# Two whole fills of an idle tile behind every third gather group of a graph layer, and fewer waits on TensorE

## The chip, the core and the metric

The kernel runs on one core of a Trainium2 chip. The metric is the device time of one execution in microseconds (us), the median of three runs. The engines are called as in the profile: PE is TensorE's matmuls and PEld its weight loads, DVE is VectorE, ACT is ScalarE, POOL is GpSimd, SP is SyncE; a name with q behind it is that engine's sequencer or DMA queue.

## The reference

Two graph convolutions with ReLU over 12,500 nodes and 200,000 edges, a residual add, and then a mixture of eight small experts (top 2) on each node, again with a residual. All of it is float32, 256 columns wide.

```python
def _gcn_conv(x, src, dst, ew, W, b, n):
    xW = x @ W
    deg = segment_sum(ew, dst, n) + 1.0
    dinv = where(deg > 0, rsqrt(deg), 0.0)
    norm = dinv[src] * ew * dinv[dst]
    agg = segment_sum(norm[:, None] * xW[src], dst, n)
    return agg + (dinv * dinv)[:, None] * xW + b

h1 = relu(_gcn_conv(layernorm(x), src, dst, ew, W1, b1, n))
h2 = relu(_gcn_conv(h1, src, dst, ew, W2, b2, n))
x = x + h2
tokens = layernorm(x)
for e in range(8):
    h = gelu(tokens @ w1[e] + b1[e])
    out = out + combine[:, e:e + 1] * (h @ w2[e] + b2[e])
return x + out
```

## The kernel before, in words

A first stage of some 425 us loads the edges, works out degrees and norms, and writes the scaled rows of `x` to a table in DRAM (`ytab[0]`). Then come two layers with the same skeleton; the code calls them `l == 0` and `l == 1`, and this text layer 1 and layer 2.

The edges, sorted by destination, are cut into 392 groups (`NG`) of 512, a group into four tiles of 128 edges (`GT`). Four groups make one of 98 turns (`NI`). For each group:

- POOL issues four indirect DMAs (line 461), here called gathers; each fetches 128 rows of 1 KB from the table into the tile `msg`, which has room for five groups (`MR`). Before the first gather of a group POOL waits on `s_part` until PE is done with the group five places earlier. This loop over `n` is written out, so POOL's program is one long list.
- DVE writes four selection matrices into `sel` (line 1047, `selection`), four groups ahead.
- PE multiplies `msg` by `sel` (line 736, `products`: 16 matmuls) into a PSUM bank, which is `part`, `psH` or `psY` in layer 1 and `part` in layer 2. DVE adds the bank into `accbuf` (line 1055).

In layer 1 PE takes two groups at a time: ahead of an even group, function `group` waits for the gathers of both. Between pairs PE does the dense product of the turn before (line 672, `sums`, behind ACT's copy `aggS`), and the transposes of its result (line 680, `turn_y2`); DVE makes `lin` and the next table's rows, SP stores them to `ytab[1]`, ACT copies the transposes back into `accbuf` (line 527, `back`, counted by `s_y2C`). Layer 2 does the same sums from `ytab[1]` and, in between, the experts of the turn before (lines 721 and 730), with ACT's gelu writing the tile `hS` (line 553). Nothing reads or writes `hS` before layer 2. POOL starts layer 2 when all of layer 1's rows are stored.

The order on each engine is the order in the program, and the engines meet only at semaphores.

Of the kernel before, what the change touches and what calls it, by code (L numbers as in the profile page):

```python
# [19 lines left out]
GT = GE // P  # L20
R = 4
MR = 5
NI = 98
NG = NI * R
# [21 lines left out]
def build(nc, x, src, dst, ew, gw1, gb1, gw2, gb2, rw, ew1, eb1, ew2, eb2, out):  # L46
    ctx = ExitStack()

    def sb(name, shape, dt=F32):
        return ctx.enter_context(nc.sbuf_tensor(name, shape, dt))  # L50
# [4 lines left out]
    def sem(name):  # L55
        return ctx.enter_context(nc.semaphore(name))
# [113 lines left out]
    hS = sb("hS", [P, 2, KD, P])  # L170
# [9 lines left out]
    def sums_of(l, n):  # L180
        return wide[n % len(wide)] if l == 0 else part[n % 2]
# [5 lines left out]
    def hold(eng):  # L187

        eng.sem_inc(held[eng], 1)
# [38 lines left out]
    s_msg = [sem(f"s_msg{r}") for r in range(MR)]  # L228
    s_sel = sem("s_sel")
    s_part = sem("s_part")  # L230
    s_added = sem("s_added")
# [10 lines left out]
    s_linD = [sem(f"s_linD{l}") for l in range(2)]  # L242
    s_y2 = sem("s_y2")
    s_y2T = sem("s_y2T")
    s_y2C = sem("s_y2C")
# [19 lines left out]
    s_y = sem("s_y")  # L265
    s_yadd = sem("s_yadd")
    s_out = sem("s_out")

    block = ctx.enter_context(nc.Block())

    def words(eng, ap, n, low, high, why="they were worked out of node numbers below N, within these bounds"):
        _, v = nc.values_load_multi_w_load_instructions(ap, engines=[eng.engine], min_val=low, max_val=high,  # L272
                                                        skip_runtime_bounds_check_because=why)
        return v[0:n]

    def general(eng):

        return words(eng, tgeneral[0:1, 0:1], 1, 0, 1)[0]
# [7 lines left out]
    def slot_word(eng, t, k):  # L286
        low, high = {C1: (PAD, DUMMY), E1: (0, NB + 1), C2: (PAD, DUMMY), E2: (0, NB + 1), ROW: (0, N - P)}[t]
        return words(eng, tslot[0:1, t, k - 1:k], 1, low, high)[0]
# [8 lines left out]
    def late(eng, l, body):  # L297

        def places(n):
            if isinstance(n, int) and n == 0 and l == 1:  # L300
                return dict(col=PAD + N - P, entry=DTOP, row=N - P)
            c = n * -P + (NB - 1) * P
            return dict(col=c + PAD, entry=n * -1 + (NB - 1), row=c)

        for n in range(2):
            body(Slot(NI + 1 + n, (NI + 1 + n) % 2, **places(n)))
        with eng.Fori(1, NB // 2) as j:
            for u in range(2):
                body(Slot(j * 2 + (NI + 1 + u), (NI + 1 + u) % 2, pair=j + (NI // 2 + 1), **places(j * 2 + u)))

    def wait(eng, s, count):
        if not isinstance(count, int):
            eng.wait_ge(s, count)
        elif count > 0:
            eng.wait_ge(s, count)

    def stand(eng, slot):
        if not isinstance(slot.k, int):
            hold(eng)
# [104 lines left out]
    @block.gpsimd  # L424
    def _(pool):
        pool.memset(ident[:, :], 0.0).then_inc(s_const, 1)
        pool.iota(iota[:, :], [[1, P]], base=0, channel_multiplier=0, allow_small_or_imprecise_dtypes=True).then_inc(s_const, 1)
        pool.wait_ge(s_const, 2)
        pool.affine_select(out=ident[:, :], in_=ident[:, :], compare_op=ALU.not_equal, fill=1.0, base=0,
                           pattern=[[-1, P]], channel_multiplier=1).then_inc(s_const, 1)  # L430

        pool.wait_ge(s_digits, 1)
        with pool.If(general(pool) > 0):
            with pool.Fori(0, NT // (2 * DT)) as j:
                for h in range(2):
                    pool.wait_ge(s_hieq, j * 2 + h + 1)
                    hold(pool)
                    pool.tensor_tensor(onehi[:, h, :, :], onehi[:, h, :, :],
                                       ewT[:, bass.ds((j * 2 + h) * DT, DT)].unsqueeze(2).broadcast_to([P, DT, NB]), ALU.mult)\
                        .then_inc(s_onehi, 1)  # L440
        with pool.Else():
            with pool.Fori(0, NI // 2) as j:
                for h in range(2):
                    pool.wait_ge(s_wheq, j * 2 + h + 1)
                    hold(pool)
                    pool.tensor_tensor(whi[:, h, :, :], whi[:, h, :, :],  # L446
                                       ewT[:, bass.ds((j * 2 + h) * R * GT, R * GT)].unsqueeze(2).broadcast_to([P, R * GT, HI]),
                                       ALU.mult).then_inc(s_whi, 1)
        for l in range(2):
            if l == 0:  # L450
                for k in range(XS):
                    pool.wait_ge(s_y1out[k], NB // XS * 16)
                pool.wait_ge(s_y1C, NB + XS)
            else:
                pool.wait_ge(s_y2out, NI * 16)
            for n in range(NG):
                q, g = l * NG + n, NG - 1 - n
                r = q % MR
                wait(pool, s_part, q - MR + 1)
                for j in range(GT):  # L460
                    pool.indirect_dma_start(msg[:, r * GT + j, :], None, ytab[l], bass.IndirectOffsetOnAxis(  # L461
                        ap=srcT[:, g * GT + j:g * GT + j + 1].bitcast(U32), axis=0)).then_inc(s_msg[r], 16)
            with pool.If(general(pool) > 0):
                pool.wait_ge(s_part, (l + 1) * NG)
                with pool.Fori(0, NG) as g:
                    pool.wait_ge(s_xidx[l], g * 16 + 16)
                    hold(pool)
                    for j in range(GT):
                        pool.indirect_dma_start(msg[:, j, :], None, ytab[l], bass.IndirectOffsetOnAxis(
                            ap=xidx[:, j:j + 1].bitcast(U32), axis=0)).then_inc(s_xmsg[l], 16)  # L470
                if l == 0:
                    pool.wait_ge(s_y2out, (NI + NB) * 16)

    @block.scalar
    def _(act):
# [93 lines left out]
        for k in range(1, NI + 1):  # L569
            s = Slot(k, k % 2, col=slot_word(act, C1, k))  # L570
# [3 lines left out]
        with act.If(general(act) > 0):  # L574
            act.wait_ge(s_xdone[0], 1)
            late(act, 0, late0)
        last = None
        for k in range(1, NI + 2):
            s = Slot(k, k % 2, col=slot_word(act, C2, k)) if k <= NI else None
# [22 lines left out]
    def _(pe):  # L602
# [32 lines left out]
        with pe.Else():  # L635

            with pe.Fori(0, NI // 2) as j:
                for h in range(2):
# [3 lines left out]
                    for r in range(R):  # L642
                        for k in range(GT):
                            m = pe.matmul(part[h][0:LO, r * HI:(r + 1) * HI], wlo[:, h, r * GT + k, :], whi[:, h, r * GT + k, :],  # L644
                                          start=(k == 0), stop=(k == GT - 1))
# [18 lines left out]

        def sums(l, s, biases_behind=1):
            pe.wait_ge(s_agg[l], s.k)
            wait(pe, s_linD[l], s.k - 1)
            if l == 1:
                wait(pe, s_bias, s.k - biases_behind)
            stand(pe, s)  # L670
            for k in range(KD):
                m = pe.matmul(ps_lin, aggS[:, k, :], gw[l][:, k, :], start=(k == 0), stop=(k == KD - 1))  # L672
            m.then_inc(s_lin[l], 1)

        def turn_y2(s):
            pe.wait_ge(s_y2, s.k)
            wait(pe, s_y2C, s.k - 1)
            stand(pe, s)
            for k in range(KD):
                t = pe.transpose(psT[:, k * P:(k + 1) * P], yS[s.u][:, k * P:(k + 1) * P], ident[:, :])  # L680
            t.then_inc(s_y2T, 1)
# [51 lines left out]
        def products(slot, tile0, sel0):  # L733
            for h in range(KD):
                for j in range(GT):
                    m = pe.matmul(slot[:, h * W:(h + 1) * W], msg[:, tile0 + j, h * P:(h + 1) * P], sel[:, sel0 + j, :],  # L736
                                  start=(j == 0), stop=(j == GT - 1))
            return m

        def group(l, n):  # L740
            q, r = l * NG + n, n % R
            m = q % MR
            if l == 0 and n % 2 == 0:

                pe.wait_ge(s_msg[(q + 1) % MR], ((q + 1) // MR + 1) * (16 * GT))
            pe.wait_ge(s_msg[m], (q // MR + 1) * (16 * GT))

            pe.wait_ge(s_sel, q + 1)
            if l == 1:
                pe.wait_ge(s_added, q - 1)  # L750
            products(sums_of(l, n), m * GT, r * GT).then_inc(s_part, 1)

        def further(l):
# [11 lines left out]
        def late0(s):  # L765
            sums(0, s)
            turn_y2(s)
# [13 lines left out]
        for i in range(NI):  # L781
            s = Slot(i, i % 2) if i else None
# [6 lines left out]
            if s:  # L789
                turn_y2(s)  # L790
        sums(0, Slot(NI, NI % 2))
        turn_y2(Slot(NI, NI % 2))
        with pe.If(general(pe) > 0):
            further(0)
# [5 lines left out]
        for i in range(NI + 2):  # L800
            s = Slot(i, i % 2) if 0 < i <= NI else None
# [511 lines left out]
```

## Time and profile before

| | us |
|---|---|
| median of 3 runs | 4755.88 (4752.65 to 4756.05) |
| the profiled execution | 4752.82 |
| its span, first to last instruction | 4751.0 |
| busy: PE, POOL, DVE, ACT | 3764.2, 3024.1, 2312.9, 724.9 |

The profiled execution is one run among others. Its time has 1.82 us outside its span. Busy time says how long an engine had something in work, over the whole span; the two layers have different limits, so the views below are taken by stretch.

### The profile page before, as it was taken

Reading aid. Unit: us, or ns where it says so; the run is one execution under the profiler, and the core shown is the slowest. Engines: PE = TensorE matmul, PEld = TensorE weight load, DVE = VectorE, ACT = ScalarE, POOL = GpSimd, SP = SyncE. Lnnn points to the kernel's source line nnn. Section 1 sums busy time; section 2 is a strip of 40 time slices with the busy share of each in tenths; the row PEclk is TensorE's granted clock in tenths of the full one; section 3 lists DMA queues with packets and bytes.
Section 4 is the critical chain, followed back from the end, with each engine's and each line's share of the span. In section 5 each row is a group of like instructions: output and inputs, shape, how many; then the busy total and the mean of one; then the engine's idle time right before and its main releaser. Section 6 shows DMA issues by size and latency. Waiting matters only on the chain.

```text
span 4751.0 us, 82233 instructions
## 1 busy us (share of the span) xinstructions
PE 3764.2 (79%) x27222; PEld 3515.3 (74%) x27223; DVE 2312.9 (49%) x8827; ACT 724.9 (15%) x2277; POOL 3024.1 (64%) x3241
## 2 busy tenths in 40 slices
PE   3444666666666666666679999999999999999999
PEld 3423665666656656665679999999999999999998
DVE  6742223333232333332346666666666666666665
ACT  1011000000000000000012222222222222222222
POOL 0103777777777777777766666666666666666663
PEclk9999777777777777777779999999999999999999
DMA  3245333333333333333333333333333333333331
GB/s 99 61 122 150 112 112 112 112 111 111 112 111 112 112 112 112 112 112 112 112 103 107 102 101 102 101 102 102 102 101 102 102 101 101 102 101 102 101 101 56
DMA packets 243540, 500.40 MB, mean 105 GB/s; under 512 B 61452, under 2 KB 141655, under 8 KB 243178
## 3 DMA queue, kind: packets, MB, share of 16 engines
q0 software_dynamic: 150528, 411.24, 30.8%
q1 hardware_dynamic: 87210, 79.56, 5.3%
q10 hardware_dynamic: 5440, 5.01, 0.4%
q8 instruction: 199, 3.26, 0.3%
q14 instruction: 163, 1.34, 0.1%
HBM read 456.90 MB, written 38.67 MB: 104 GB/s over the span
## 4 chain that ended last, share of the span: by engine, by line
PE 50%; POOL 30%; issue 12%; DVE 3%; DMA 2%; DVEq 1%; SPq 1%; ACT 0%; POOLq 0%; ACTq 0%
POOL msg L461 30%; PE part L736 15%; PE psY L730 15%; PE psH L721 15%; PE psG L672 2%; DMA msg<-ytab,srcT 1%; PE psG L712 1%; DVE accbuf L989 1%; DVEq L272 1%; PE psT L697 1%; DVE msg L1037 0%; PE psY L736 0%; PE psT L689 0%; SPq L350 0%; PE psH L736 0%
## 5 line engine op out<-in xcount | busy, mean ns | idle before, releaser
L461 POOL DMA_INDIRECT msg<-ytab,srcT x3136 | 2988.5, 953 | 1434.1 <-issue 1051.0
L736 PE MATMUL part<-sel,msg 128*128 128x96 f32 x8384 | 1145.7, 298 | 260.8 <-DMA msg<-ytab,srcT 260.7
L736 PEld LDWEIGHTS part<-sel,msg 128*128 128x128 f32 x8384 | 1119.3, 215 | 288.4 <-DMA msg<-ytab,srcT 256.0
L721 PEld LDWEIGHTS psH<-tokS,w_s 128*128 128x128 f32 x6272 | 808.2, 192 | 35.4
L730 PE MATMUL psY<-w_s,hS 128*128 128x256 f32 x3136 | 829.2, 387 | 0.0
L1047 DVE TENSOR_SCALAR sel<-iota,relT,ewT 128x96 f32<-128x96 f32 x3136 | 827.8, 341 | 2.5 <-ACT accbuf L514 1.6
L721 PE MATMUL psH<-tokS,w_s 128*128 128x128 f32 x6272 | 810.8, 275 | 0.0
L553 ACT ACTIVATE hS<-psH,b_s 128x128 f32<-128x128 f32 x1568 | 489.9, 363 | 1586.0 <-PE psH L721 1585.8
L1055 DVE TENSOR_TENSOR accbuf<-accbuf,part 128x192 f32 x524 | 185.7, 354 | 1065.4 <-PE part L736 1065.2
L730 PEld LDWEIGHTS psY<-w_s,hS 128*128 128x128 f32 x3136 | 542.7, 191 | 78.2 <-issue 32.5
L736 PE MATMUL psH<-sel,msg 128*128 128x96 f32 x2080 | 387.3, 373 | 240.7 <-DMA msg<-ytab,srcT 240.7
L736 PEld LDWEIGHTS psH<-sel,msg 128*128 128x128 f32 x2080 | 376.4, 284 | 261.4 <-DMA msg<-ytab,srcT 261.4
L736 PE MATMUL psY<-sel,msg 128*128 128x96 f32 x2080 | 382.7, 370 | 228.8 <-DMA msg<-ytab,srcT 228.8
L736 PEld LDWEIGHTS psY<-sel,msg 128*128 128x128 f32 x2080 | 371.9, 282 | 249.5 <-DMA msg<-ytab,srcT 249.5
L527 ACT ACTIVATE accbuf<-psT 128x256 f32 x98 | 37.5, 383 | 1848.6 <-PE psT L680 1848.6
L1175 DVE SCALAR_TENSOR_TENSOR mix<-psY,comb,mix 128x256 f32<-128x256 f32 x588 | 282.6, 481 | 53.7 <-PE psY L730 32.2
L1055 DVE TENSOR_TENSOR accbuf<-accbuf,psH 128x192 f32 x130 | 46.1, 354 | 465.3 <-PE psH L736 465.3
L1055 DVE TENSOR_TENSOR accbuf<-accbuf,psY 128x192 f32 x130 | 46.1, 354 | 449.2 <-PE psY L736 449.2
L672 PE MATMUL psG<-gw,aggS 128*128 128x256 f32 x784 | 205.3, 384 | 1.1 <-ACT aggS L522 1.1
L644 PE MATMUL part<-sel 128*16 128x6 f32 x3136 | 97.7, 173 | 124.9 <-POOL sel L446 124.9
L644 PEld LDWEIGHTS part<-sel 128*16 128x16 f32 x3136 | 91.5, 103 | 131.1 <-issue 131.1
L446 POOL TENSOR_TENSOR sel<-sel,ewT 128x96 f32<-128x96 f32 x98 | 34.7, 354 | 232.1 <-DVE sel L942 232.0
(167 smaller groups left out, 1947.0 us busy)
## 6 DMA issues: line engine op xcount, KB each, us to landing
msg<-ytab,srcT POOLq DMA_INDIRECT x3136
msg<-in_x SPq DMA_DIRECT2D x194, 128.0 KB, 2.1
ytab<-xS SPq DMA_DIRECT2D x99, 128.0 KB, 1.9
ytab<-msg SPq DMA_DIRECT2D x98, 128.0 KB, 1.7
xS<-in_x SPq DMA_DIRECT2D x98, 128.0 KB
out<-res SPq DMA_DIRECT2D x98, 128.0 KB
w_s<-in_L_ffn_w ACTq DMA_DIRECT2D x2, 2048.0 KB
accbuf<-in_dst SPq DMA_DIRECT2D x1, 588.0 KB
```

The costliest lines, as they stand in the source:

```text
L272: _, v = nc.values_load_multi_w_load_instructions(ap, engines=[eng.engine], min_val=low, max_val=high, skip_runtime_bounds_check_because=why)
L461: pool.indirect_dma_start(msg[:, r * GT + j, :], None, ytab[l], bass.IndirectOffsetOnAxis(ap=srcT[:, g * GT + j:g * GT + j + 1].bitcast(U3 ...
L553: g = act.activation(hS[:, e % 2, m, :], psH[e % 2][:, m * P:(m + 1) * P], ACT.Gelu, bias=b1_s[:, e, m:m + 1])
L644: m = pe.matmul(part[h][0:LO, r * HI:(r + 1) * HI], wlo[:, h, r * GT + k, :], whi[:, h, r * GT + k, :], start=(k == 0), stop=(k == GT - 1))
L672: m = pe.matmul(ps_lin, aggS[:, k, :], gw[l][:, k, :], start=(k == 0), stop=(k == KD - 1))
L697: m = pe.matmul(ps_lg, tokS[s.u][:, k, :], rwT[:, k, :], start=(k == 0), stop=(k == KD - 1))
L721: mm = pe.matmul(psH[e % 2][:, m * P:(m + 1) * P], w1_s[:, e, k, m * P:(m + 1) * P], tokS[s.u][:, k, :], start=(k == 0), stop=(k == KD - 1))
L730: mm = pe.matmul(psY[e % 2][:, 0:D], hS[:, e % 2, m, :], w2_s[:, e, m, :], start=(m == 0), stop=(m == KD - 1))
L736: m = pe.matmul(slot[:, h * W:(h + 1) * W], msg[:, tile0 + j, h * P:(h + 1) * P], sel[:, sel0 + j, :], start=(j == 0), stop=(j == GT - 1))
L1047: t = v.tensor_scalar(sel[:, r * GT + j, :], iota[:, 0:W], relT[:, g * GT + j:g * GT + j + 1], ewT[:, g * GT + j:g * GT + j + 1], ALU.is_e ...
L1055: v.tensor_tensor(to, to, sums_of(q // NG, q % NG)[:, 0:KD * W].rearrange("p (k w) -> p k w", k=KD), ALU.add).then_inc(s_added, 1)
L1175: v.scalar_tensor_tensor((mix if e < NEXP - 1 else res[s.u])[:, :], psY[e % 2][:, 0:D], comb[s.u][:, e:e + 1], (mix if e else front[s.u])[ ...
```

## The change

POOL fills the whole of `hS` (128 partitions by 512 words) with zeros, twice, behind the gathers of every third group of layer 1: 130 times, 260 fills. Each fill waits on the count of the fills before it (`s_rest`). ACT waits for all 260 before its layer 2. On PE, in layer 1, the odd group of a pair has no wait of its own any more and the even one waits for the selections of both; `sums` in layer 1 no longer waits for `s_linD` and `turn_y2` no longer for `s_y2C`. In layer 2 PE's waits stand as before, in another order of the lines.

```diff
+    s_rest = sem("s_rest")
...
                 for j in range(GT):
                     pool.indirect_dma_start(msg[:, r * GT + j, :], None, ytab[l], bass.IndirectOffsetOnAxis(
                         ap=srcT[:, g * GT + j:g * GT + j + 1].bitcast(U32), axis=0)).then_inc(s_msg[r], 16)
+                if l == 0 and n % 3 == 2:
+
+                    for u in range(2):
+                        wait(pool, s_rest, n // 3 * 2 + u)
+                        pool.memset(hS[:, :, :, :], 0.0).then_inc(s_rest, 1)
...
+        act.wait_ge(s_rest, NG // 3 * 2)
         last = None
...
         def sums(l, s, biases_behind=1):
             pe.wait_ge(s_agg[l], s.k)
-            wait(pe, s_linD[l], s.k - 1)
             if l == 1:
+
+                wait(pe, s_linD[l], s.k - 1)
                 wait(pe, s_bias, s.k - biases_behind)
...
         def turn_y2(s):
+
             pe.wait_ge(s_y2, s.k)
-            wait(pe, s_y2C, s.k - 1)
...
-            if l == 0 and n % 2 == 0:
+            if l == 1:
+                pe.wait_ge(s_msg[m], (q // MR + 1) * (16 * GT))
+                pe.wait_ge(s_sel, q + 1)
+                pe.wait_ge(s_added, q - 1)
+            elif n % 2 == 0:
 
                 pe.wait_ge(s_msg[(q + 1) % MR], ((q + 1) // MR + 1) * (16 * GT))
-            pe.wait_ge(s_msg[m], (q // MR + 1) * (16 * GT))
-
-            pe.wait_ge(s_sel, q + 1)
-            if l == 1:
-                pe.wait_ge(s_added, q - 1)
+                pe.wait_ge(s_msg[m], (q // MR + 1) * (16 * GT))
+
+                pe.wait_ge(s_sel, q + 2)
             products(sums_of(l, n), m * GT, r * GT).then_inc(s_part, 1)
```

On POOL, the start of layer 1 before: a row is a line of the kernel, what it does, and how often in a row; `s_part` is PE's count of finished groups.

```order
L461 DMA msg<-ytab0,srcT 128x256 [waits s_y1out4,s_y1out5,s_y1out3,s_y1out6,s_y1out2,s_y1C,s_y1out1,s_y1out0]
L461 DMA msg<-ytab0,srcT 128x256 x19
L461 DMA msg<-ytab0,srcT 128x256 [waits s_part]
L461 DMA msg<-ytab0,srcT 128x256 x3
L461 DMA msg<-ytab0,srcT 128x256 [waits s_part]
```

The same place of POOL in the changed kernel, where the gather is line 462 and the fill line 468.

```order
L462 DMA msg<-ytab0,srcT 128x256 x11
L468 MEMSET hS 128x512
L468 MEMSET hS 128x512 [waits s_rest]
L462 DMA msg<-ytab0,srcT 128x256 x8
L462 DMA msg<-ytab0,srcT 128x256 [waits s_part]
L462 DMA msg<-ytab0,srcT 128x256 x3
L468 MEMSET hS 128x512 [waits s_rest] x2
L462 DMA msg<-ytab0,srcT 128x256 [waits s_part]
```

No gather is moved past another; two fills stand between the twelfth gather and the next, and so on after every twelve.

On PE, two pairs of groups in layer 1 before, with the dense product (line 672) and the transposes (line 680) between them.

```order
L736 MATMUL psH0<-sel,msg 128x96 [waits s_sel,s_msg3,s_msg4]
L736 MATMUL psH0<-sel,msg 128x96 x7
L736 MATMUL psH1<-sel,msg 128x96 [waits s_sel,s_msg4]
L736 MATMUL psH1<-sel,msg 128x96 x7
L672 MATMUL psG<-gw0,aggS 128x256 [waits s_linD0,s_agg0]
L672 MATMUL psG<-gw0,aggS 128x256
L736 MATMUL psY0<-sel,msg 128x96 [waits s_sel,s_msg0,s_msg1]
L736 MATMUL psY0<-sel,msg 128x96 x7
L736 MATMUL psY1<-sel,msg 128x96 [waits s_sel,s_msg1]
L736 MATMUL psY1<-sel,msg 128x96 x7
L680 MATMUL psT<-ident,xS0 128x128 [waits s_y2C,s_y2]
```

The same two pairs in the changed kernel.

```order
L744 MATMUL psH0<-sel,msg 128x96 [waits s_sel,s_msg3,s_msg4]
L744 MATMUL psH0<-sel,msg 128x96 x7
L744 MATMUL psH1<-sel,msg 128x96 x8
L680 MATMUL psG<-gw0,aggS 128x256 [waits s_agg0]
L680 MATMUL psG<-gw0,aggS 128x256
L744 MATMUL psY0<-sel,msg 128x96 [waits s_sel,s_msg0,s_msg1]
L744 MATMUL psY0<-sel,msg 128x96 x7
L744 MATMUL psY1<-sel,msg 128x96 x8
L688 MATMUL psT<-ident,xS0 128x128 [waits s_y2]
```

The work of PE and its order are the same; four waits of these two pairs are gone.

## Rows read from the trace of the kernel before

**Rows 1.** The page: PE's and POOL's busy tenths in 40 slices of the span.

```profile
PE   3444666666666666666679999999999999999999
POOL 0103777777777777777766666666666666666663
```

**Rows 2.** Busy time of each engine by stretch: layer 1, then layer 2.

```profile
core 0: us, PE busy (x) PEld busy (x) DVE busy (x) ACT busy (x) POOL busy (x), PEclk, DMA share, GB/s
425.00:2391.00 1966.00, 1252.84 (x6820) 1185.74 (x6820) 594.19 (x2151) 77.13 (x193) 1487.41 (x1568) 0.75 0.39 112
2403.00:4751.00 2348.00, 2328.47 (x16954) 2193.71 (x16954) 1469.54 (x5673) 592.38 (x1960) 1501.06 (x1568) 0.99 0.35 100
```

**Rows 3.** The chain that ended last, 420 to 2420 us, by line.

```profile
by line: POOL msg L461 70.2%; issue 22.9%; DMA msg<-ytab,srcT 3.0%; PE part L736 1.3%; PE psY L736 1.1%; PE psH L736 1.0%; DMA ytab<-xS 0.2%; DVE msg L1037 0.1%; DMA ytab<-msg 0.1%; PE psG L672 0.1%; DVE lin L1104 0.0%; ACT aggS L522 0.0%; 
```

**Rows 4.** POOL by line, 425.7 to 2390.45 us: count, busy, mean ns, idle before.

```profile
L461 POOL DMA_INDIRECT msg<-ytab,srcT x1568 | 1487.4, 949 | 634.6 <-issue 628.2 <-PE psH L736 2.1 <-PE psY L736 2.1
```

**Rows 5.** Waits, 425 to 2391 us: who for whom, total, times, longest.

```profile
PE psH L736 <- DMA msg<-ytab,srcT: 240.7, 65, 6.0
POOL msg L461 <- PE psH L736: 2.1, 7, 0.3
```

**Rows 6.** Timeline, 1499 to 1518 us: start, duration, engine, what, idle before.

```profile
1500.01 5.44 PE L736 MATMUL psH<-sel,msg 128*128 128x96 f32 x32 [2.43 <-DMA msg<-ytab,srcT]
1503.45 0.95 POOL L461 DMA_INDIRECT msg<-ytab,srcT  x1 [0.30 <-PE psH L736]
1503.68 1.04 DVE L1047 TENSOR_SCALAR sel<-iota,relT,ewT 128x96 f32<-128x96 f32 x4
...
1509.70 0.95 POOL L461 DMA_INDIRECT msg<-ytab,srcT  x1 [0.30 <-issue]
...
1510.30 5.44 PE L736 MATMUL psY<-sel,msg 128*128 128x96 f32 x32 [3.96 <-DMA msg<-ytab,srcT]
```

**Rows 7.** POOL by line, 0 to 2 us: two fills of other sizes.

```profile
L426 POOL MEMSET ident<- 128x128 f32 x1 | 0.2, 204 | 0.3 <-POOLq L1303 0.3
...
L1303 POOL MEMSET const-float32-1.0<- 128x1 f32 x1 | 0.1, 104 | 0.0
```

**Rows 8.** Timeline of POOL at the program's start.

```profile
0.28 0.10 POOL L1303 MEMSET const-float32-1.0<- 128x1 f32 x1
0.31 0.11 POOL L1303 MEMSET const-bfloat16-1.0<- 128x1 bf16 x1
...
0.75 0.20 POOL L426 MEMSET ident<- 128x128 f32 x1 [0.29 <-POOLq L1303]
1.00 0.23 POOL L427 IOTA iota<- 128x128 f32 x1
1.39 0.29 POOL L429 TENSOR_SCALAR_AFFINE_SELECT ident<-ident 128x128 f32<-128x128 f32 x1 [0.17 <-POOL iota L427]
```

**Rows 9.** Timeline of POOL, the first gathers of layer 1.

```profile
425.72 1.13 POOL L461 DMA_INDIRECT msg<-ytab,srcT  x1 [157.29 <-issue]
427.15 1.00 POOL L461 DMA_INDIRECT msg<-ytab,srcT  x1 [0.30 <-issue]
428.45 0.95 POOL L461 DMA_INDIRECT msg<-ytab,srcT  x1 [0.30 <-issue]
```

**Rows 10.** Timeline, from layer 1's last gather to layer 2's first.

```profile
2389.47 0.95 POOL L461 DMA_INDIRECT msg<-ytab,srcT  x1 [0.30 <-issue]
...
2392.20 3.81 PE L736 MATMUL part<-sel,msg 128*128 128x96 f32 x32 [2.50 <-DMA msg<-ytab,srcT]
...
2402.93 0.94 POOL L461 DMA_INDIRECT msg<-ytab,srcT  x1 [12.51 <-DMA ytab<-xS]
```

**Rows 11.** Timeline, a place of layer 2 where POOL waits for PE.

```profile
3002.07 1.92 PE L736 MATMUL part<-sel,msg 128*128 128x96 f32 x16
...
3004.26 0.94 POOL L461 DMA_INDIRECT msg<-ytab,srcT  x1 [2.39 <-PE part L736]
...
3005.51 0.95 POOL L461 DMA_INDIRECT msg<-ytab,srcT  x1 [0.31 <-issue]
```

**Rows 12.** DVE by line, 425 to 2391 us: the selections.

```profile
L1047 DVE TENSOR_SCALAR sel<-iota,relT,ewT 128x96 f32<-128x96 f32 x1567 | 416.4, 340 | 0.1
```

## The prediction, made before the changed kernel ran

> **What bounds the kernel now.** Begin with the busy slices [rows 1]: the span falls into a first stage, a stretch where POOL shows sevens and PE sixes, and a stretch where PE shows nines. The table by stretch [rows 2] puts numbers to it. In layer 1 PE is busy for 1252.8 us of 1966 and so idle for 713; in layer 2 it is busy for 2328.5 of 2348. So layer 2 belongs to PE. For layer 1 look at the chain that ended last [rows 3]: 70.2% of it are the gathers and 22.9% is "issue", time in which POOL waited for nothing that the profile shows; PE's products make up little more than 3%. POOL's own group [rows 4] says the same: 1568 gathers of 949 ns. The idle time put down to issue, 628.2 us, holds the 157.29 us ahead of the first gather [rows 9]; the remaining 471 us over 1567 gathers are 0.30 us each. A gather therefore comes every 1.25 us, from 425.72 [rows 9] to 2389.47 [rows 10]: 1963.75 us over 1567 steps is 1.253. POOL hardly ever waits for PE there (each of three lines such as 2.1 us in all [rows 5]; the longest of these is 0.3, no more than the gap that every gather has), while PE waits for the gathers of every pair, 240.7 us on one of its three kinds of bank alone [rows 5]. At 1503.45 [rows 6] one sees both: POOL goes on at its pace, PE starts pairs at 1500.01 and 1510.30, ten microseconds apart, which are eight gathers.
>
> So in layer 1 whatever is put into POOL's list between two gathers delays every later gather, unless it fits into the 0.30 us or is paid back.
>
> **The change, part by part.** *The fills.* 392 groups give 130 places with two fills each, the last behind group 389, with two groups still to gather: all 130 lie ahead of layer 1's last gather. The trace has no fill of 128 by 512, but it has one of 128 by 1 with 104 ns and one of 128 by 128 with 204 ns [rows 7]. The step is 100 ns for 127 words, 0.787 ns a word, and 512 words cost 104 + 511 x 0.787 = 506 ns. Bounds: 204 ns, if the time did not grow beyond 128 words; 4 x 204 = 816 ns, if all of it grew with the words. I take 506, since both rows are fills of the same engine and the line through them is the nearest thing to a measurement.
>
> The gap ahead of the first fill: IOTA starts 0.05 us behind the fill of `ident`, 1.00 against 0.75 + 0.20 [rows 8]. The other bound is the 0.30 that stands ahead of each gather. I take 0.05, because the 0.30 goes with the gather and not with what stood before it: in layer 2 PE's products end at 3002.07 + 1.92 = 3003.99, and the gather that waited for them starts at 3004.26, 0.27 later [rows 11].
>
> The second fill waits for the first one's count. The nearest row is AFFINE_SELECT behind IOTA, a wait of POOL on itself: 0.17 us [rows 8]; bounds 0.05 and 0.30.
>
> The gather behind the second fill has its 0.30 us as any gather has, so nothing is added; if it could begin under the fill, up to 0.30 is saved.
>
> One place costs 0.05 + 0.506 + 0.17 + 0.506 = 1.23 us, and 130 of them 160 us. Lowest by these bounds: 0 + 0.408 + 0.05 - 0.30 = 0.16 us, 21 us in all; highest: 0.30 + 1.632 + 0.30 = 2.23 us, 290 us.
>
> Who is behind the fills? The next gathers on POOL, then PE, which starts a pair when its second group has landed, then DVE, ACT and SP, which follow PE. None of them can make up the time: the work left behind the last gather is short [rows 10], and it is paid as before. Layer 2 begins when layer 1's rows are stored, so it moves back as a whole.
>
> *DVE beside the fills.* The selections are busy for 416.4 us of layer 1 [rows 12], 21% of it, 340 ns each. If a fill that meets one had to wait for it in full, and each of the 260 met one, that would be 88 us; by share it is 21% of half that, since a fill meets an operation in its middle on average: 9 us. I take nothing, because the gather that starts at 1503.45 runs under four selections from 1503.68 and still takes 0.95 us, like the one at 1509.70 with no selection beside it [rows 6]. The Trainium skill, SBUF — State Buffer, section "Who interferes with whom", says that GpSimd and DVE share a pair of SBUF ports as an exclusive lock that a `tensor_scalar` in a two-port mode takes for its whole instruction. The row at 1503.45 shows no such delay for a gather; no run yet shows it for a fill. By that rule the sum would go up by at most the 88 us above. A DVE held up by a fill costs nothing: it is busy for 594 us of 1966 [rows 2].
>
> *PE's waits.* The odd group's own waits, `s_linD` and `s_y2C` cost nothing today that could be won: a pair's 32 matmuls stand in one piece of 5.44 us [rows 6], and a shorter pair would only lengthen the wait for the next gather, of which there are 713 us. Without that cover a wait might be worth some hundredths of a microsecond. The even group now asks for both selections at once: DVE's run at 1503.68 is for groups four places on, that is for the pair after next, so it is done long before; no wait arises. *ACT's wait* is met when group 389's fills are done, two groups before layer 1's last gather, and ACT's layer 2 comes later. Nothing.
>
> **One small thing at the end.** Layer 1's last pair took 3.81 us [rows 10] where others took 5.44 [rows 6]: whether PE's clock is up when the last pair lands shifts the end by about 2 us once. That is noise here.
>
> The sum, against the profiled execution: 4752.8 (span 4751.0 and 1.8 around it) + 160 = 4913. The median of the runs lies 3.1 us above that execution, so the forecast for a median is 4916.
>
> **The rivals.** *The ends overlap.* The one-word fills at 0.28 and 0.31 start 0.03 apart though each lasts 0.10 [rows 8]: POOL can begin one operation before the last has ended, if nothing orders them. Only the two fills are ordered by a count. If the next gather begins 0.30 early, a place costs 0.93 and the time is 4877. Against it: consecutive gathers, which nothing orders either, keep their 0.30 gap 1568 times.
>
> *The fill is dearer.* 816 ns a fill, by the words, or a lock: 0.05 + 0.17 + 1.63 = 1.85 us, 241 us, 4997; with the upper gaps, 2.23 us and 5046. For it: two small fills are a short lever for 512 words.
>
> *The fills run beside the gathers,* because POOL's gather needs only a part of the engine: then a place costs at most its gaps, 0 to 0.45 us, and the time is 4756 to 4814. Within this lies the case that nothing can be measured. Against it: the second fill and the gather behind it stand in the same list, and no row shows a compute operation of POOL under a gather.
>
> *The pause pays.* If gathers ran faster for having been interrupted, because some queue behind POOL drains, the change could win. It decides at 1.23 us over 12 gathers, 0.10 us each: a spacing of 1.15 instead of 1.25. If the whole 0.30 went, twelve gathers would win 3.6 us against 1.23, 308 us over the layer, and the time would be 4448. Against it stand three pauses that the trace already has: after 157 us the first gathers start 1.43 and 1.30 apart [rows 9], and a later one after 12.51 us takes 0.94, where its neighbours take 0.95 [rows 10]; after 2.39 us the next starts 1.25 later [rows 11]. A pause gives nothing back.
>
> **How the numbers follow.** The forecast as worked out, a place costing 1.05 to 1.55 us, 4892 to 4957: 62%. Overlapping ends, 4860 to 4892: 13%. A dearer fill, 4957 to 5046 or more: 15%. Fills beside the gathers, 4756 to 4860: 6%, half of it within 0.2%. The pause pays: 4%. I take 0.2%, 9.5 us, as what a measurement can tell from no change. From these cases: faster 4%, same 3%, slower 93%. The range from 4872 to 5000 holds the forecast's 62, some 9 of the overlap and some 11 of the dearer fill, 82%; what lies outside is 4 and 4 of these two and the two last rivals.
>
> **What the changed profile would show.** 260 fills of about 506 ns on POOL, the second 0.17 behind the first; from the twelfth gather's end to the next gather's start 1.53 us instead of 0.30; all other gathers still 1.25 apart; POOL's busy time up by 132 us to about 3156; layer 1's gathers stretched from 1965 to about 2125 us; PE's idle time in layer 1 up by the same 160 us, its pairs not shorter in any way that shows at the end; layer 2 still 2348 us. The prediction is wrong if the fills lie under gathers, if gathers behind fills come closer than 1.25, or if a fill is nearer to 816 ns.

## The result, and the profile after

The changed kernel is slower: 4883.06 us against 4755.67 (medians of eight runs each), a ratio of 1.0269 (95% interval 1.0258 to 1.0280), +127 us. The forecast was 4916 and +160, its range 4872 to 5000. The profiled execution has a span of 4881.1 us, 130.1 more than before.

By stretch, with the columns of [rows 2], the changed kernel reads:

```profile
core 0: us, PE busy (x) PEld busy (x) DVE busy (x) ACT busy (x) POOL busy (x), PEclk, DMA share, GB/s
425.00:2520.00 2095.00, 1297.84 (x6820) 1230.81 (x6820) 616.33 (x2152) 77.23 (x194) 1627.09 (x1828) 0.73 0.36 105
2535.00:4881.00 2346.00, 2328.83 (x16954) 2194.28 (x16954) 1469.21 (x5668) 592.32 (x1960) 1499.14 (x1567) 0.99 0.35 100
```

PE's work in layer 2 is the same to a microsecond. The first layer has grown, and POOL's busy time in it has risen by 140 us. POOL by line, 420 to 2530 us, as in [rows 4]:

```profile
L462 POOL DMA_INDIRECT msg<-ytab,srcT x1568 | 1488.0, 949 | 615.1 <-issue 613.0 <-PE psH L744 1.8 <-PE psY L744 0.3
L468 POOL MEMSET hS<- 128x512 f32 x260 | 139.8, 538 | 7.5
```

The gathers are as long as before, and as many. Between them stand 260 fills of 538 ns. The 7.5 us of idle time ahead of them belong to 130 second fills: 0.058 us is the whole hop on the count. One place of the timeline, the twelfth gather, its two fills and the next gathers:

```profile
1528.66 0.95 POOL L462 DMA_INDIRECT msg<-ytab,srcT  x1 [0.30 <-issue]
1529.91 0.95 POOL L462 DMA_INDIRECT msg<-ytab,srcT  x1 [0.30 <-issue]
1530.85 1.12 POOL L468 MEMSET hS<- 128x512 f32 x2
1532.13 0.95 POOL L462 DMA_INDIRECT msg<-ytab,srcT  x1 [0.16 <-issue]
1533.39 0.95 POOL L462 DMA_INDIRECT msg<-ytab,srcT  x1 [0.30 <-issue]
```

From 1529.91 to 1532.13 are 2.22 us, where two gathers otherwise lie 1.25 apart: this place cost 0.97. The gather behind the fills starts 0.16 us after them, not 0.30. The Trainium skill, Perfetto Trace Analysis, section "GPSIMD Engine Instruction", advises timing this engine by the spacing of starts rather than by the spans shown. By spacing, this place times 130 is 0.97 x 130 = 126 us, against the 127 of the runs.

The two ends of layer 1, to set beside [rows 9] and [rows 10]:

```profile
426.37 1.13 POOL L462 DMA_INDIRECT msg<-ytab,srcT  x1 [157.09 <-issue]
```

```profile
2518.05 0.95 POOL L462 DMA_INDIRECT msg<-ytab,srcT  x1 [0.30 <-issue]
...
2521.02 5.44 PE L744 MATMUL part<-sel,msg 128*128 128x96 f32 x32 [4.01 <-DMA msg<-ytab,srcT]
...
2532.87 0.95 POOL L462 DMA_INDIRECT msg<-ytab,srcT  x1 [13.87 <-DMA ytab<-xS]
```

First to last gather: 2518.05 - 426.37 = 2091.7 against 1963.75, +127.9. The start is 0.65 later, the way from the last gather to layer 2's first takes 14.82 against 13.46 (+1.4; the last pair now takes 5.44), and layer 2 takes 4881.1 - 2532.87 = 2348.2 against 2348.1. These add up to the 130.1 of the spans.

### The profile page after: what moved, and what is told of

The parts are those of the page before. It is cut to its first block, busy times and chain, and to the rows that moved or that the text cites. A ratio compares the mean times of both kernels' runs of the same rounds, so it can differ in the third digit from the quotient of the medians.

```text
span 4881.1 us, 82103 instructions
## 1 busy us (share of the span) xinstructions
PE 3811.1 (78%) x27222; PEld 3562.7 (73%) x27223; DVE 2335.3 (48%) x8827; ACT 724.8 (15%) x2277; POOL 3163.6 (65%) x3501
## 4 chain that ended last, share of the span: by engine, by line
PE 48%; POOL 33%; issue 12%; DVE 3%; DMA 2%; DVEq 1%; SPq 1%; ACT 0%; POOLq 0%; ACTq 0%
POOL msg L462 30%; PE psY L738 15%; PE psH L729 14%; PE part L744 14%; POOL hS L468 3%; PE psG L680 2%; PE psG L720 1%; DVE accbuf L999 1%; DVEq L273 1%; PE psT L705 1%; SPq L351 0%; DMA msg<-ytab,srcT 0%; PE psT L697 0%; DVE msg L1047 0%; DMA msg<-in_x 0%
## 5 line engine op out<-in xcount | busy, mean ns | idle before, releaser
L744 PE MATMUL part<-sel,msg 128*128 128x96 f32 x8384 | 1175.6, 303 | 332.4 <-DMA msg<-ytab,srcT 332.4
L744 PEld LDWEIGHTS part<-sel,msg 128*128 128x128 f32 x8384 | 1149.3, 220 | 359.8 <-DMA msg<-ytab,srcT 327.8
L1057 DVE TENSOR_SCALAR sel<-iota,relT,ewT 128x96 f32<-128x96 f32 x3136 | 845.7, 352 | 2.5 <-ACT accbuf L520 1.6
L744 PE MATMUL psH<-sel,msg 128*128 128x96 f32 x2080 | 406.2, 386 | 274.5 <-DMA msg<-ytab,srcT 274.5
L744 PEld LDWEIGHTS psH<-sel,msg 128*128 128x128 f32 x2080 | 395.3, 297 | 295.1 <-DMA msg<-ytab,srcT 295.1
```

The source lines that it names most:

```text
L1057: t = v.tensor_scalar(sel[:, r * GT + j, :], iota[:, 0:W], relT[:, g * GT + j:g * GT + j + 1], ewT[:, g * GT + j:g * GT + j + 1], ALU.is_e ...
```

## The experiments

The theory: in layer 1 POOL's list is the path; a place costs what its fills take, plus the 0.16 us that the next gather keeps behind them, less the 0.30 us that would have stood there anyway. By the rows above that is 2 x 0.538 + 0.058 + 0.16 - 0.30 = 0.99 us, 129 us for 130. The rivals: PE's dropped waits won back the 33 us by which the forecast was too high; or the fills' own price is not what their rows say. Each run below is set against runs of the kernel before that were taken with it on the same chip.

**One part of the change at a time.** `e1_waits_only` is the change without its fills; `e2_fills_only` has the fills on PE's old waits. The lines here are the first one's difference from the changed kernel; all later ones are differences from the kernel before, with three dots where lines are left out.

```diff
...
-                if l == 0 and n % 3 == 2:
-                    for u in range(2):
-                        wait(pool, s_rest, n // 3 * 2 + u)
-                        pool.memset(hS[:, :, :, :], 0.0).then_inc(s_rest, 1)
...
-        act.wait_ge(s_rest, NG // 3 * 2)
...
```

> PE's waits are dropped and merged as in the change, no fills. Theory (PE has cover in layer 1, the waits are worth nothing): 4756, within 0.2% of before. Rival (the 33 us by which the change cost less than the forecast came from PE's dropped waits): about 4723.

Measured: 4755.87 against 4755.95, ratio 0.9998 (0.9989 to 1.0007).

> The fills of the change on PE's old waits. Theory (the fills are the whole change): 4883, +127 us. Rival (PE's dropped waits won 33 us of what the fills cost): 4916.

Measured: 4883.95 against 4755.95, ratio 1.0267 (1.0251 to 1.0282). The fills are the whole change, and the waits are worth nothing. In the run with the waits alone PE waits for the gathers as long as before, 244.0, 240.4 and 232.3 us by kind of bank (716.7 in all against 713.1), of which this is the last:

```profile
PE psH L737 <- DMA msg<-ytab,srcT: 232.3, 65, 6.0
```

**Fewer and smaller fills.** `e3_one_fill` has one whole fill a place; `e4_two_halves` has two of half the tile with the count between; `e5_halves_no_wait` drops that count. PE's waits are the old ones here and in all that follows.

```diff
...
+                if l == 0 and n % 3 == 2:
+                    wait(pool, s_rest, n // 3)
+                    pool.memset(hS[:, :, :, :], 0.0).then_inc(s_rest, 1)
...
```

> One whole fill a place in place of two, 130 in all. Theory (a place costs its fills at 0.54 us and the hop between them, less 0.15 us once, because the gather behind a fill starts 0.16 after it and not 0.30): 0.54 - 0.15 = 0.39 us a place, 51 us, 4807. Rival (cost goes with the number of fills, half the change's): 64 us, 4819. Rival (0.30 is saved once at each place by overlap, the fill costs more than its row): 2 f - 0.30 = 0.98 gives f = 0.64 and 0.34 a place, 44 us, 4800.

Measured: 4806.71 against 4755.95, ratio 1.0106 (1.0091 to 1.0122), +51. Its POOL timeline has one fill between two gathers:

```profile
1507.98 0.94 POOL L462 DMA_INDIRECT msg<-ytab,srcT  x1 [0.30 <-issue]
1508.92 0.54 POOL L466 MEMSET hS<- 128x512 f32 x1
1509.63 0.95 POOL L462 DMA_INDIRECT msg<-ytab,srcT  x1 [0.16 <-issue]
```

1509.63 - 1507.98 - 1.25 = 0.40 us a place. The theory's figure was met to a microsecond. The interval is some 43 to 58 us, so the time excludes the 64 us of the rival that counts fills, but not the 44 of the one with a dearer fill; the row does, since its fill takes 0.54 us and not 0.64.

```diff
...
+                    for u in range(2):
+                        wait(pool, s_rest, n // 3 * 2 + u)
+                        pool.memset(hS[:, u, :, :], 0.0).then_inc(s_rest, 1)
...
```

> Two fills of 256 words a place instead of two of 512, with the count between them. By the fills of 128 words (204 ns) and 512 words (538 ns) a fill of 256 should take 0.315 us. Theory: 2 x 0.315 + 0.05 - 0.15 = 0.53 us a place, 69 us, 4825. Rival (time goes with the words alone, so two halves cost what one whole fill costs): 0.39 us, 51 us, 4807.

Measured: 4827.15 against 4755.95, ratio 1.0151 (1.0135 to 1.0166), +71. Words alone do not set the price: two halves cost 20 us more than one whole.

> As the two halves, but the second fill does not wait for the first one's count. Theory (the hop in the change was only about 0.05 us): at most 0.05 us a place less than the two halves with the count, 7 us, 4818. Rival (the hop is 0.17 us as the forecast took it, and something else made the change cheaper): 22 us less, 4803.

Measured: 4816.16 against 4757.90, ratio 1.0121 (1.0106 to 1.0137), +58, 13 us less than with the count. That lies between the 7 us at most that the theory allowed and the rival's 22, and the intervals of the two runs, some 50 to 65 us here and 64 to 79 with the count, rule out neither. The trace does: the hop with the count is 0.058 us, as in the change, and not 0.17, but leaving the count out saves more than the hop. Without it the second fill begins before the first has ended: the two take 0.58 us together, with the count 0.70.

```profile
1512.25 0.58 POOL L467 MEMSET hS<- 128x256 f32 x2
1512.99 0.95 POOL L462 DMA_INDIRECT msg<-ytab,srcT  x1 [0.16 <-issue]
```

The same place of the two halves with the count:

```profile
1501.69 0.70 POOL L467 MEMSET hS<- 128x256 f32 x2
1502.54 0.95 POOL L462 DMA_INDIRECT msg<-ytab,srcT  x1 [0.16 <-issue]
```

0.12 us x 130 is 16 us by these two places, against the 13 measured. So the count costs its hop of 0.058 and an overlap of about as much.

**The same fills in layer 2.** `e6_layer2` leaves layer 1 as it was and puts the 260 fills behind every third group of layer 2, into the layer-1 weights, which are idle by then.

```diff
...
+                if l == 1 and n % 3 == 2:
+                    for u in range(2):
+                        wait(pool, s_rest, n // 3 * 2 + u)
+                        pool.memset(gw[0][:, :, :], 0.0).then_inc(s_rest, 1)
```

> The same 260 fills behind every third group of layer 2 instead of layer 1, into a tile that is idle there. Theory (in layer 2 POOL waits for PE, so the fills eat its waiting): 4756 to 4766. Rival (a fill between gathers costs its length wherever it stands): 4883.

Measured: 4759.01 against 4757.90, ratio 1.0002 (0.9993 to 1.0011). The same fills are free there. POOL by line in layer 2, first before, from 2395 us on:

```profile
L461 POOL DMA_INDIRECT msg<-ytab,srcT x1568 | 1501.1, 957 | 799.6 <-issue 422.8 <-PE part L736 364.2 <-DMA ytab<-xS 12.5
```

and with the fills:

```profile
L462 POOL DMA_INDIRECT msg<-ytab,srcT x1568 | 1489.6, 950 | 669.5 <-issue 413.5 <-PE part L741 242.3 <-DMA ytab<-xS 13.8
L467 POOL MEMSET gw<- 128x512 f32 x260 | 138.8, 534 | 7.5
```

POOL's waiting for PE fell from 364.2 to 242.3 us: the fills ate 122 us of it, about what they cost in layer 1.

**Short fills behind every gather.** The 0.16 us behind a fill raised a question: does a fill save 0.14 us? Then a fill shorter than that would make the kernel faster. `e7_word_each` puts a fill of one word behind each of layer 1's 1568 gathers.

```diff
...
+                    if l == 0:
+                        c = n * GT + j
+                        wait(pool, s_rest, c - 511)
+                        pool.memset(hS[:, c % 512 // 256, c % 256 // P, c % P:c % P + 1], 0.0).then_inc(s_rest, 1)
...
+        act.wait_ge(s_rest, NG * GT)
...
```

> One fill of a single word (0.10 us by the fills at the program's start) behind each of the 1568 gathers of layer 1, none elsewhere. Theory (a gather behind a fill starts 0.16 us after the fill's end, and 0.30 us after another gather's): 0.10 + 0.16 - 0.30 = -0.04 us a gather, 63 us faster, 4693; it breaks even at a fill of 0.15 us. Rival (the 0.14 us is only hidden at a pause, and each fill costs at least its own 0.10 us): 157 us slower, 4913.

Measured: 4758.44 against 4757.90, ratio 1.0000 (0.9990 to 1.0009). Both were wrong: 1568 fills cost nothing and win nothing.

```profile
1499.93 0.95 POOL L462 DMA_INDIRECT msg<-ytab,srcT  x1 [0.19 <-issue]
1500.87 0.12 POOL L467 MEMSET hS<- 128x1 f32 x1
1501.18 0.95 POOL L462 DMA_INDIRECT msg<-ytab,srcT  x1 [0.19 <-issue]
1502.13 0.11 POOL L467 MEMSET hS<- 128x1 f32 x1
```

Gather to gather it is 1.25 us still, and 0.30 from a gather's end to the next one's start, 0.19 of them behind the fill as a rule. The theory was mended to this: a gather starts at the later of two times, 0.30 us behind the gather before it or 0.16 us behind a fill between them. `e8_128_each` and `e9_64_each` try it on both sides of the 0.14 us, with 128 and 64 words (`hS[:, c % 4 // 2, c % 2, :]` and half of that, the count at `c - 3` and `c - 7`).

> As the one-word fill behind each of the 1568 gathers of layer 1, but of 128 words, 0.22 us by the line through the fills of 256 and 512 words (326 and 538 ns). Theory (a gather starts at the later of two times, 0.30 us behind the gather before it or 0.16 us behind a fill between them): 0.22 + 0.16 - 0.30 = 0.08 us a gather, 125 us, 4883. Rival (any fill shorter than 0.30 us is free): 4758. Rival (the one-word fill was just at the limit, and each nanosecond beyond its 0.12 us counts): 0.10 us a gather, 157 us, 4914.

Measured: 4895.47 against 4755.27, ratio 1.0297 (1.0280 to 1.0314), +140.

> The same with 64 words, 0.165 us by that line. Theory (the later of the two times): 0.025 us a gather, 39 us, 4796. Rival (any fill shorter than 0.30 us is free): 4758. Rival (each nanosecond beyond the one-word fill counts): 0.045 us a gather, 71 us, 4828.

Measured: 4802.48 against 4755.27, ratio 1.0100 (1.0083 to 1.0117), +47. Free fills are out in both. In us the intervals are some 133 to 149 and 39 to 56. The theory's 39 lies at the edge of the second, its 125 fall 8 short of the first, because the fills were longer than the line had them; the other rival's 157 and 71 exceed both. POOL by line, 128 words:

```profile
L467 POOL MEMSET hS<- 128x128 f32 x1568 | 353.7, 226 | 0.7
```

and 64 words:

```profile
L467 POOL MEMSET hS<- 128x64 f32 x1568 | 270.5, 172 | 0.8
```

With these durations the rule gives 0.226 + 0.16 - 0.30 = 0.086 us, 135 us, and 0.172 + 0.16 - 0.30 = 0.032 us, 50 us. Measured were 140 and 47. This agreement was worked out after the runs, from their own rows, and it is partly luck: the gathers of layer 1 had grown too, to 1497.3 and 1496.2 us in all against 1487.4, which is 10 and 9 us of the 140 and the 47 and is in no term of the rule. Why they grew is open.

The traces also limit the rule. Some fills take longer than their fellows, up to 0.28 us with 64 words. Two places, first of 128 words, then of 64:

```profile
1048.05 0.96 POOL L462 DMA_INDIRECT msg<-ytab,srcT  x1 [0.17 <-issue]
1049.00 0.34 POOL L467 MEMSET hS<- 128x128 f32 x1
1049.51 0.95 POOL L462 DMA_INDIRECT msg<-ytab,srcT  x1 [0.16 <-issue]
```

```profile
1184.18 0.95 POOL L462 DMA_INDIRECT msg<-ytab,srcT  x1 [0.16 <-issue]
1185.12 0.27 POOL L467 MEMSET hS<- 128x64 f32 x1
1185.46 0.95 POOL L462 DMA_INDIRECT msg<-ytab,srcT  x1
```

Behind the long fill of 128 words the gather starts 0.16 us after its end. Behind the long fill of 64 words it starts 0.07 us after it, and 0.33 behind the gather before, as at every other place of that run (0.328 to 0.334). With one word it is 0.30 to 0.32 at every place, though single fills take up to 0.25. So a gather keeps 0.16 us to the recorded end of a fill of 128 words or more, but not to that of a long-lasting shorter one. What it waits for there is open.

No run beat the kernel before.

## Why the prediction was right, and where it missed

**What bounds layer 1: right.** The gathers kept their 949 ns and 1.25 us, the fills lengthened the list by 127.9 us, and nothing behind POOL made up any of it. The pair of experiments with the fills in layer 1 and in layer 2 shows it: +128 us and nothing.

**The price of a place: mis-sized.** The forecast had 1.23 us, measured are 127.9 / 130 = 0.98; from the twelfth gather's end to the next gather's start it had 1.53 us, and the row shows 1.27. The time, 4883, lies in the band given to the rival *the ends overlap* (4860 to 4892, 13%), not in the forecast's own (4892 to 4957, 62%); it is inside the stated range only because the range took in most of that rival. Term by term:

- The gap ahead of the first fill was put at 0.05 us; the fill starts where the gather ends, 1530.85 against 1529.91 + 0.95. That is 6 us less.
- A fill was put at 506 ns from two rows; it takes 538. That is 8 us more. The line through the small fills held to 6%, so the rival of a dearer fill is out.
- The hop on the count was put at 0.17 us, from AFFINE_SELECT behind IOTA; it is 0.058. This cost the forecast 15 us. The row was the nearest one, but another operation stood in it, and its low bound, 0.05, was near the truth.
- "The gather behind the second fill has its 0.30 us as any gather has, so nothing is added" is the step that failed most: that gather starts 0.16 us behind the fill. 0.14 us x 130 is 18 us. The reading behind it, that the 0.30 goes with the gather and not with what stood before it, was half of it: between two gathers of layer 1 part of the 0.30 runs on under a fill. The row of layer 2 where a gather starts 0.27 after PE's release [rows 11] has a wait before the gather and no operation of POOL, so it could not show this. The rival had an effect of this kind, but with the gather beginning 0.30 early; no gather began under a fill.

Together -6 + 8 - 15 - 18 = -31 us, of the 33 by which the forecast was too high.

**PE's and ACT's waits: right.** Dropping PE's waits alone moves the time by nothing (0.9989 to 1.0007). ACT's wait had no run of its own; the last fill starts at 2508.6 us, ahead of the last gather, and layer 2 is no longer than before. That PE's pair could be late by its clock also showed: the last pair took 5.44 us instead of 3.81, the granted clock being 0.68 on average (2521.0 to 2526.4 us) where it was 1.00, its upper level of 2.4 GHz, before (2392 to 2396 us).

**DVE beside the fills: right in sum, wrong in the reason.** The forecast took nothing because a gather under four selections showed no delay. The fills and DVE do hold each other up, and DVE pays most of it. In the changed kernel's timeline a `tensor_scalar` of 128 by 256, line 1121, that meets the second of two fills takes 0.76 us:

```profile
1578.82 1.12 POOL L468 MEMSET hS<- 128x512 f32 x2
1578.83 0.46 DVE L1114 SCALAR_TENSOR_TENSOR lin<-psG,dinv,gb 128x256 f32<-128x256 f32 x1
1579.32 0.76 DVE L1121 TENSOR_SCALAR xS<-lin,dinv 128x256 f32<-128x256 f32 x1
```

At another place of that timeline the fills come second and take 1.20 us instead of 1.12:

```profile
1514.60 0.35 DVE L1121 TENSOR_SCALAR xS<-lin,dinv 128x256 f32<-128x256 f32 x1
1514.79 1.20 POOL L468 MEMSET hS<- 128x512 f32 x2
```

By the summary of that line its median is 354 ns and its longest 814, where before they were 353 and 595. So the trace before had stretched operations already, with nothing but gathers on POOL: its selections, with a median of 323 ns, took up to 562. The forecast looked at the gather's own time alone.

The Trainium skill, SBUF — State Buffer, "Who interferes with whom", says that, of GpSimd and a DVE instruction in a two-port mode, whoever issues first holds the shared ports for its whole instruction. The second place agrees with it: the `tensor_scalar` is ahead and keeps its 0.35 us, and the fills lose 0.08. The first does not by its recorded starts: the second fill begins at some 1579.4 (the two end at 1579.94, and no fill takes less than 0.52), behind the `tensor_scalar`, which is held up all the same. Which was really first there is not shown.

DVE's busy time in layer 1 rose by 22 us (616.33 against 594.19), and it is still idle for 1479 of the 2095 us there. What the fills lost to DVE is in their mean of 538 ns already: the shortest took 524, so it is at most 260 x 0.014 = 3.6 us.

**The other rivals.** No gather ran faster for a pause: the gathers after the fills stand 1.25 apart as before. That fills run beside a gather did not happen either, since a fill starts where the gather ends; but behind each gather there is room for a short fill, and one of a single word (0.12 us) is free.

## What to carry to other kernels

Ask first whose list is the path in the stage in question: the same 260 operations cost 127 us where POOL's list set the pace and nothing where POOL waited for PE. Price an inserted operation by what it does to the spacing of its neighbours' starts, not by its own length: a gap that the neighbour would have had anyway takes up part of it, and a short operation can vanish in it. When a term is taken from a row of another operation, its low bound deserves as much weight as the row.

## What the runs showed of the hardware beyond the forecast

- A gather on POOL starts 0.30 us behind the end of the gather before it, and behind fills of 128 words or more between them 0.15 to 0.17 us after the fill's end. A fill of 0.12 us in every gap costs nothing; fills of 0.172 and 0.226 us cost 47 and 140 us over 1568 gathers, of which 9 and 10 are the gathers' own growth. What POOL does in the 0.30 us, no row shows.
- Fills of float32 words over 128 partitions took 0.12, 0.17, 0.23, 0.33 and 0.54 us on average for 1, 64, 128, 256 and 512 words.
- Two fills that no count orders overlap: two of 0.33 us took 0.58 together, and 0.70 with a count between them.
